# TensorE's order in a Mamba-2 mixer: the second convolution chunk of x, moved behind the second chunk of the scan

**Profiler page.** How to read it: one execution, slowest core, us unless ns; L and a number is a source line. 1 busy time by engine, 2 the same in 40 slices (tenths; PEclk the granted TensorE clock), 3 DMA queues, 4 the chain that set the end, 5 groups by cost and what they waited for, 6 DMA issues and landing times. The chain is left out here.

```text
span 699.8 us, 18221 instructions
## 1 busy us (share of the span) xinstructions
PE 587.6 (84%) x5034; PEld 511.5 (73%) x5034; DVE 553.1 (79%) x2152; ACT 479.3 (68%) x1229; POOL 430.7 (62%) x456
## 2 busy tenths in 40 slices
PE   6679999999999999999999963079999999999300
PEld 3467888878788887888788753079999999989300
DVE  2646898899889888998898775468998989989275
ACT  2576787878777787878787742068888888878300
POOL 2112327767676766677668667617777777767574
PEclk9879999999999999999999965579999999999755
DMA  6152335444442543444334621367777777767199
GB/s 211 56 152 99 116 93 153 142 135 119 157 135 86 175 157 118 131 136 156 105 108 148 166 73 43 108 166 190 208 195 203 207 197 200 201 186 193 43 385 334
DMA packets 89654, 108.19 MB, mean 155 GB/s; under 512 B 11330, under 2 KB 66244, under 8 KB 87540
## 3 DMA queue, kind: packets, MB, share of 16 engines
q1 hardware_dynamic: 70708, 81.68, 40.9%
q0 software_dynamic: 8768, 18.24, 7.6%
q10 hardware_dynamic: 10112, 7.49, 3.3%
HBM read 77.27 MB, written 23.80 MB: 144 GB/s over the span
## 5 line engine op out<-in xcount | busy, mean ns | idle before, releaser
L1635 POOL DMA_INDIRECT pair_out<-yb,target x144 | 145.5, 1010 | 60.5 <-issue 45.3
L718 POOL DMA_INDIRECT lists<-ext,pos x128 | 131.7, 1029 | 34.8 <-issue 34.1
L791 ACT ACTIVATE seg<-csb,cs 128x128 f32<-128x128 f32 x256 | 81.5, 391 | 24.9 <-DVE wts L1250 24.1
L90 PE MATMUL bank<-hs_hi,w_up_hi 128*128 128x256 f32 x288 | 88.4, 307 | 0.6
L92 PE MATMUL bank<-hs_hi,w_up_lo 128*128 128x256 f32 x288 | 81.9, 284 | 0.0
L91 PE MATMUL bank<-hs_lo,w_up_hi 128*128 128x256 f32 x288 | 81.8, 284 | 0.0
L1710 PE MATMUL bank<-wo_sb,act_t 128*128 128x128 f32 x576 | 76.6, 276 | 2.9 <-DVE act_t L1754 2.9
L90 PE MATMUL bank<-tap_x_hi,h_hi 128*128 128x256 f32 x256 | 74.6, 292 | 0.0
L92 PE MATMUL bank<-tap_x_hi,h_lo 128*128 128x256 f32 x256 | 73.3, 286 | 0.0
L91 PE MATMUL bank<-tap_x_lo,h_hi 128*128 128x256 f32 x256 | 73.2, 286 | 0.0
L1710 PEld LDWEIGHTS bank<-wo_sb,act_t 128*128 128x128 f32 x576 | 70.6, 192 | 3.5 <-DVE act_t L1754 1.8
(11 more groups left out here) (259 smaller groups left out, 1752.9 us busy)
## 6 DMA issues: line engine op xcount, KB each, us to landing
w1b<-w SPq DMA_DIRECT2D x72, 258.0 KB
csb<-cs_rows SPq DMA_DIRECT2D x16, 1024.0 KB, 4.7
xb<-lists SPq DMA_DIRECT2D x72, 132.0 KB
pair<-pair_out SPq DMA_DIRECT2D x16, 512.0 KB, 9.9
ecs<-ecs_rows SPq DMA_DIRECT2D x32, 192.0 KB
xa<-u SPq DMA_DIRECT2D x16, 256.0 KB, 4.6
xr<-u SPq DMA_DIRECT2D x16, 256.0 KB
c_both<-bc_t SPq DMA_DIRECT2D x32, 128.0 KB
```

Source lines behind the costliest of these rows:

```text
L90: pe.matmul(out, left_hi, right_hi, start=start, stop=False)
L718: pool.indirect_dma_start(out=g.lists, out_offset=bass.IndirectOffsetOnAxis(ap=pos[q][:, k, c:c + 1], axis=0), in_=ext[:, c, :], in_offset ...
L791: last = act.activation(seg[c % 2][:, h, :], csb[q][:, m, :], ACT.Relu, bias=cs[q][:, m:m + 1])
L1635: pool.indirect_dma_start(out=g.pair_out, out_offset=bass.IndirectOffsetOnAxis(ap=target[q][:, s:s + 1], axis=0), in_=yb[q][:, s, :], in_o ...
```

**Starting point.**

| what | value |
|---|---|
| median of 3 runs | 703.12 us (702.46 to 706.0) |
| the profiled execution's own time | 701.56 us |
| its span | 699.8 us |
| TensorE matmul busy | 587.6 us (84%) |
| TensorE weight load busy | 511.5 us (73%) |
| VectorE busy | 553.1 us (79%) |
| ScalarE busy | 479.3 us (68%) |
| TensorE busy, 284 to 307 us (mixer) | 22.40 of 23.00 us, granted clock 1.00 |
| VectorE busy, same stretch | 20.75 of 23.00 us |
| TensorE busy, 307 to 331 us (mixer) | 23.40 of 24.00 us, granted clock 1.00 |

**Reference program.**

```python
h = _layernorm(x) * (1 + ca) + sa                       # x: (16, 512, 128)
zxbcdt = h @ W_in1.T
xBC = zxbcdt[..., D_INNER:D_INNER + CHANNELS]
dt = softplus(zxbcdt[..., D_INNER + CHANNELS:]); A_t = dt * A
conv = conv_general_dilated(xBC.T, conv_w, (1,), [(3, 0)]) + conv_b   # all channels, 4 taps
conv = maximum(conv, 0) + prelu_a * minimum(conv, 0)
x, Bmat, Cmat = split(conv)                             # 256, 64, 64
# scan over chunks of 128 tokens:
A_cumsum = cumsum(A)
Y_diag = einsum('bcln,bcsn,bhcls,bcshp->bclhp', C, B, exp(segsum(A)), X)
states = einsum('bcln,bhcl,bclhp->bchpn', B, decay_states, X)         # carried from chunk to chunk
Y_off  = einsum('bcln,bchpn,bhcl->bclhp', C, states_off, exp(A_cumsum))
u2 = gelu(h @ W_in2.T)
g = u2 * (Y_diag + Y_off)
x = x + ga * (_layernorm(g) * ln_g + ln_b) @ W_in3.T
...
h = _layernorm(x) * (1 + cb) + sb
x = x + gb * top2_of_8_experts(h)
```

**Patch.** In each round, `conv_x(f, 1)` leaves its place between `x_t(a)` and `sums_t(f)` and comes behind `new_state(b, 1)`, directly in front of `gelu_in(f, 0)`. Nothing else is altered; the same instructions run.

```diff
                 if has(b, 2):
                     x_t(*a)
                 if has(b, 1):
-                    conv_x(*f, 1)
                     sums_t(*f)
                 if has(b, 0):
                     scan(b, r, q, 1)
                     new_state(b, r, q, 1)
                 if has(b, 1):
+                    conv_x(*f, 1)
                     gelu_in(*f, 0)
                     conv_bc(*f, (0, 1))
```

**Outcome.** The kernel now needs 2.2% more time.

The kernel became slower. The median is 717.57 us over 4 runs (715.42 to 719.06), against 702.79 us over 4 runs of the kernel before; the ratio is 1.0219 with a 95% interval of 1.018 to 1.0259.

The account below looks back on a forecast made before the run. TensorE was taken to bound the mixer's 23.58 us round; each round grows by 1.50 - 0.12 = 1.38 us, and 15 x 1.38 = 20.7 us leads to about 724 us. Predicted 723.5 us, 8 times in 10 between 716 and 728.

Parts of the forecast that it names:

- the state copy is what binds the scan: Scan's second chunk: its state leaves ScalarE at 268.11 us, so it starts at about 268.13 instead of 268.25.
- the moved chunk costs its length behind the scan: In front of Gelu's product, where TensorE had no idle time to fill, the convolution adds 1.50 us.
- the loop from the transposes to the scan takes 13.9 us whatever TensorE does between: Mixer round, first part: VectorE works almost without a gap and releases ScalarE's state copy, so 13.9 us stays.
- some 14 or 15 rounds pay, taken as 15: Of the mixer's 16 rounds, those with both scan and next sequence's convolution grow: 15 x 1.38 = 20.7 us.
- the loss is not won back further on: Rest of the mixer round: the state's time is tied to TensorE itself, so about 1.38 us a round remains lost.
- the rival by which the state would come 1.4 us earlier: VectorE gets ahead, the chunk fills the scan's third chunk's wait, time stays about 703 us; within 0.5% given 0.05.

**Why the prediction was right in its direction and too high by 6 us.**

The measured 717.57 us lies inside the range given, 716 to 728 us, and 5.9 us below the 723.5 us named; by the medians the change cost 14.78 us.

The main cause: the moved convolution chunk was a filler. In the order before, TensorE worked on it for 1.50 us while ScalarE finished the state that the scan's second chunk reads; in the new order TensorE stands still there for 0.73 + 0.42 = 1.15 us in the round read and does the chunk afterwards, where it had no idle time. With another piece of work, Gelu's input product, put into the empty place and the chunk left behind the scan, the kernel took 705.99 us instead of 717.57. That is 4.2 us over the kernel before.

- **That the state copy is what binds the scan** was right. The scan starts 0.10 us after the copy's end. With the small transpose of the sums moved out of the way, behind the scan's second chunk, TensorE waits 1.42 us in one piece for the copy, and the kernel took 716.89 us; with ScalarE's copy moved ahead of the decay arguments of chunk 3 it took 707.33 us. The longest wait that the profile after names, 0.73 us in the round read for VectorE's copy of the sums, is not the binding one.
- **That the moved chunk costs its length behind the scan** was right but for 0.07 us: the part from the scan to the next transposes grew from 9.56 to 10.99 us, by 1.43 us against 1.50 forecast.
- **That the loop from the transposes to the scan takes 13.9 us whatever TensorE does between** is the step that failed. In the round read of the kernel before the state was ready 268.11 - 254.23 = 13.88 us after the transposes began; in the changed kernel it is ready after 276.74 - 263.35 = 13.39 us. So the first part of the round gave back 0.53 us, not 0.12, and the round grew by 0.90 us, not 1.38. VectorE waited 0.53 us for the transposes as before, but its small operations behind them became faster. In the round of the kernel before, three of them took 0.54 to 0.66 us each, one under the end of GpSimd's scatter and two while GpSimd multiplied x by its decays; now GpSimd is through with the scatter in time, starts that multiplication 0.55 us earlier in the round, and two are stretched. With GpSimd's multiplication cut to one column of each head all of them took 0.17 to 0.19 us. Nor was the 13.9 us fixed in the kernel before: in an early round without a scatter GpSimd started as early as now, and the state was ready after 13.39 us. That the multiplication stretches them is shown by cutting it down; that GpSimd's earlier start spares the third is read from these timelines and was not tried alone.
- **That some 14 or 15 rounds pay, taken as 15**: 14 did. In the first of the 15 TensorE does not wait ahead of the scan's second chunk, and from the scan's first matmuls to the transposes that round takes 12.8 us in both kernels. From the first to the last transposes the mixer grew by 13.81 us, all of it in 14 rounds, so 13.81 / 14 = 0.99 us a round on the mean; against the forecast 15 x 1.38 = 20.7 us, one round too many makes 1.4 us of the error and the 0.39 us a round, 14 times, the other 5.5 us. (These 6.9 us are of the two profiled executions; the medians are 5.9 us apart from the forecast.)
- **That the loss is not won back further on** was right, against the rival by which the state would come 1.4 us earlier and the moved chunk would fill a wait of the scan's third chunk: the state came 0.49 us earlier, and from the second chunk to the third it now takes 4.89 us, where it took 3.46 us. Neither kernel has a wait there in the round read, so there was nothing to fill.

**What to carry to other kernels.**

On an engine that is always busy, work in front of an urgent operation is not always in its way: look at when the operation's last input arrives, and count how much of the work only hides that wait. If something is to be moved out of such a place, put something of about the same length into it, or make the input come earlier first. When several waits follow each other, the longest in the list need not be the one that binds; take it away in thought and see what the next one is released by. A latency read from the trace is not a constant of the kernel when other engines shift against each other: here some 0.4 us of it went with one small operation more or less that GpSimd held up.

**What the runs showed of the hardware.**

VectorE's 128x16 operation with two inputs in SBUF took 0.48 to 0.56 us while GpSimd multiplied 128x256 values, and 0.17 us when GpSimd multiplied 128x4 (in the rounds read). The reduction between two such operations, with one input, took 0.17 us under the same full multiplication. The Trainium skill, page "SBUF — State Buffer", section "Who interferes with whom", says that a VectorE instruction with two SBUF inputs contends with a GpSimd instruction that reads SBUF, while one with a single input, outside the two-port modes, does not; the trace agrees with both, 0.54 and 0.17 us.

A price of 0.4 us on an operation of 0.17 us is small, but it fell on the loop that sets the mixer's round, and small operations were stretched three times in the round read of the kernel before and twice in that of the kernel after.
